# Two attention layers with 16 and 8 heads: the first head's masks beside the projection, masks in pairs, drains over two banks, two wide tiles

## The edit

- L0: the compares of tiles 0 to 9 of the first head are made between the value copies of the projection (`EARLY` 3 becomes 10), and their masks between the conversions of the adjacency. The adjacency slots are moved out of the place of mask tiles 0 to 7. The scores are stored from ACT's queue and not from SyncE's.
- PE begins the first unit of each layer with the first part of the value table (before: with all three parts); in L0 it waits for the last projection copy only ahead of bank 4.
- Both layers: one DVE instruction makes the masks of two tiles (`PAIR` 2), one makes two second masks, one drains two banks. The places of the drains, the normalising and the table building in the unit move. The compares of DVE stand after the masks.
- L0: wide tiles 0 and 1 in place of 0, 4, 8 and 12; DVE compares tiles 5 and 13 in place of 6 and 13; the loop body holds 4 units in place of 2.

```diff
@@ -28,18 +28,19 @@
 PARTS = 3
 UNITS = 16
 FREED0 = 8
-AHEAD = 3
-
-
-NORM_AT = (5, 7, 9, 10)
-THR_AT, HIGH_AT, MIDDLE_AT, BUILD_AT = 3, 10, 13, (3, 11, 14)
+AHEAD = 4
+PAIR = 2
+
+
+NORM_AT = (6, 8, 10, 12)
+THR_AT, HIGH_AT, MIDDLE_AT, BUILD_AT = 0, 10, 13, (4, 10, 14)
 X1_LAG = 7
 BANKS = 8
 
 FIRST_PARTS = (slice(0, T // 2), slice(T // 2, T - 2), slice(T - 2, T))
 FIRST_SHARES = len(FIRST_PARTS)
-EARLY = 3
 ADJ_SLOTS = 4
+ADJ_TILE = 8
 MASKS0 = 2 * T
 BIG = 2.0 ** 80
 SIGNS = 0x80808080
...
-L0 = Layer("l0", 16, 2, (6, 13), tuple(range(0, T, 4)), (8, 4))
-L1 = Layer("l1", 8, 4, (), (), (8, 8))
+L0 = Layer("l0", 16, 4, (5, 13), (0, 1), (8, 4), 10)
+L1 = Layer("l1", 8, 4, (), (), (8, 8), 4)
 LAYERS = (L0, L1)
 
 
@@ -241,22 +243,22 @@
             return ab[:, 0:T * 2 * lay.H].rearrange("p (t c) -> p t c", t=T)
 
         def adj_slot(s):
-            o = (1 + s) * N if s < 3 else PACK0 // 4 + T * L0.TILE
+            o = (2 * N, 3 * N, ROW0 // 4 + N, PACK0 // 4 + T * L0.TILE)[s]
             return flat[:, o:o + N]
...
-        def firsts(lay, t):
-            return flat.bitcast(f8)[:, t * lay.W:(t + 1) * lay.W]
-
-        def seconds(lay, s, t):
+        def firsts(lay, t, tiles=1):
+            return flat.bitcast(f8)[:, t * lay.W:(t + tiles) * lay.W]
+
+        def seconds(lay, s, t, tiles=1):
             use = (len(lay.split_tiles) * s + lay.split_tiles.index(t)) % lay.SECOND
             if use >= lay.OWN_SECOND:
                 o = (use - lay.OWN_SECOND) * lay.W
-                return w_proj[:, 1, :, :].rearrange("p k n -> p (k n)").bitcast(f8)[:, o:o + lay.W]
+                return w_proj[:, 1, :, :].rearrange("p k n -> p (k n)").bitcast(f8)[:, o:o + tiles * lay.W]
             o = SECOND_AT[lay.name] + use * lay.W
-            return flat.bitcast(f8)[:, o:o + lay.W]
+            return flat.bitcast(f8)[:, o:o + tiles * lay.W]
 
         def row(lay, slot):
             o = ROW_AT[lay.name] // 4 + slot * lay.W
...
@@ -349,12 +354,11 @@
                     sp.wait_ge(adj_made, t - ADJ_SLOTS + 1)
                 sp.dma_start(adj_slot(t % ADJ_SLOTS), adjT[t * P:(t + 1) * P, :])\
                     .then_inc(adj_in_done[t % ADJ_SLOTS], 16)
-                if t == 3:
-                    store_rows(L0)
-                if t == 11:
+                if t == 7:
                     sp.wait_ge(S["l0", "a_rows_out"], 64)
                     load_row(L0, 0, 0)
-            sp.wait_ge(S["l0", "ab_ready"], 1)
+
+            sp.wait_ge(adj_made, T)
             load_row(L0, 0, 1)
             for dst, src in ((b1_sb[:, :], b1), (b2_sb[:, :], b2), (b3_sb[:, :], b3)):
                 sp.dma_start(dst, src).then_inc(const_in, 16)
@@ -458,7 +462,7 @@
                 nc.scalar.activation(parts(L1, slot)[:, tiles, :, 1, :], prod[:, 0:width(tiles)],
                                      ACT.Copy).then_inc(S["l1", "mid_made"], 1)
 
-            def compares(lay, v_left):
+            def compares(lay, v_left, early_share):
 
 
                 n = lay.name
@@ -479,8 +483,6 @@
                 def unit(q, s, done=0):
                     if not done:
                         unit_in(q, s)
-                    elif lay is L0:
-                        act.wait_ge(adj_made, T)
                     share = (lay.pack_slot(s + lay.UH), lay.share(s), lay.SB * q + (s + 1 + FIRST_SHARES))
                     build = lay is L1 and not (isinstance(q, int) and q == lay.Q - 1 and s >= lay.SB - lay.UH)
                     for c in range(done, len(mine)):
@@ -493,19 +495,24 @@
                         if build and mine[c] == MIDDLE_AT:
                             middle(*share)
 
-                early = len([t for t in mine if t < EARLY])
+                early = len([t for t in mine if t < lay.EARLY])
                 def first_parts(i):
                     if lay is L1:
                         high(0, FIRST_PARTS[i], i + 1)
                         middle(0, FIRST_PARTS[i], i + 1)
 
+                done = 0
                 for t in v_left:
-                    c = t - (T - 1 - early)
-                    if c == 0:
+                    here = min(early - done, early_share(t))
+                    if here and not done:
                         first_parts(0)
                         unit_in(0, 0)
-                    if 0 <= c < early:
+                    for c in range(done, done + here):
+                        if lay is L0 and mine[c] == ADJ_TILE:
+
+                            act.wait_ge(adj_made, T)
                         compare(0, 0, c)
+                    done += here
                     copy_v(lay, t)
                     if t == T - 2:
                         first_parts(1)
@@ -518,11 +525,18 @@
                 for s in range(lay.SB):
                     unit(lay.Q - 1, s)
 
-            for t in range(8):
+            for t in range(4):
                 copy_v(L0, t)
+
+            act.wait_ge(S["l0", "scores_copied"], 1)
+            for c in range(4):
+                act.dma_start(rows[0:L0.H, c * 512:(c + 1) * 512], scT[32 * c:32 * c + L0.H, :])\
+                    .then_inc(S["l0", "a_rows_out"], 16)
+            copy_v(L0, 4)
+            copy_v(L0, 5)
             exps(L0)
-            act.wait_ge(S["l0", "a_rows_out"], 64)
-            compares(L0, range(8, T))
+            copy_v(L0, 6)
+            compares(L0, range(7, T), lambda t: 2 if t == 7 else 1)
 
 
             for t in range(-1, T + X1_LAG):
@@ -550,7 +564,7 @@
             exps(L1)
             act.wait_ge(S["l1", "a_rows_out"], 64)
             act.wait_ge(x1_out, 16 * T)
-            compares(L1, range(11, T))
+            compares(L1, range(11, T), lambda t: (t > 11) + (t == 12))
 
 
             def enc_exp(t):
@@ -734,45 +748,51 @@
                                             255.0, ALU.is_ge, ALU.mult)\
                         .then_inc(S[n, "compare_made"], 1)
 
-                def mask(q, s, t):
-                    if t in mine:
-                        c = mine.index(t)
-                        dve.wait_ge(S[n, "compare_made"], SB * len(mine) * q + (len(mine) * s + c + 1))
-                    else:
-                        c = theirs.index(t)
+                def masks(q, s, t):
+
+                    for u in range(t, t + PAIR):
+                        if u in mine:
+                            c = mine.index(u)
+                            dve.wait_ge(S[n, "compare_made"], SB * len(mine) * q + (len(mine) * s + c + 1))
+                    last = [u for u in range(t, t + PAIR) if u in theirs]
+                    if last:
+                        c = theirs.index(last[-1])
                         dve.wait_ge(S[n, "step_made"], SB * len(theirs) * q + (len(theirs) * s + c + 1))
-                    tile = firsts(lay, t).bitcast(u32)
+                    tiles = firsts(lay, t, PAIR).bitcast(u32).rearrange("p (t n) -> p t n", t=PAIR)
                     nc.vector.scalar_tensor_tensor(
-                        out=tile, in0=tile, scalar=SIGNS, in1=near(lay, s, t).bitcast(u32),
-                        op0=ALU.bitwise_xor, op1=ALU.bitwise_and).then_inc(S[n, "first_made"], 1)
-
-                def second(q, s, t):
+                        out=tiles, in0=tiles, scalar=SIGNS, in1=near_pair(lay, s, t).bitcast(u32),
+                        op0=ALU.bitwise_xor, op1=ALU.bitwise_and).then_inc(S[n, "first_made"], PAIR)
+
+                def seconds_of(q, s, t):
 
                     if t in lay.whole_tiles:
                         return
                     split = lay.split_tiles
-                    back = split.index(t) - lay.SECOND
+                    last = t + PAIR - 1
+                    back = split.index(last) - lay.SECOND
                     if back >= 0:
                         slot_free(dve, dve_gate, lay, q, s + 1, split[back])
                     else:
                         slot_free(dve, dve_gate, lay, q, s, split[back + len(split)])
-                    dve.wait_ge(S[n, "first_made"], T * SB * q + (T * s + t + 1 + MASKS0))
+                    dve.wait_ge(S[n, "first_made"], T * SB * q + (T * s + last + 1 + MASKS0))
                     dve.sem_inc(dve_gate, 1)
-                    nc.vector.tensor_scalar(seconds(lay, s, t).bitcast(u32), firsts(lay, t).bitcast(u32),
+                    nc.vector.tensor_scalar(seconds(lay, s, t, PAIR).bitcast(u32),
+                                            firsts(lay, t, PAIR).bitcast(u32),
                                             SIGNS, 1, ALU.bitwise_and, ALU.logical_shift_right)\
-                        .then_inc(S[n, "second_made"], 1)
+                        .then_inc(S[n, "second_made"], PAIR)
 
                 c = lay.GROUP
                 per = lay.per_bank * 2
 
-                def drain_bank(q, s, b):
-
-                    dve.wait_ge(S[n, "acc_ready"], SB * BANKS * q + (BANKS * s + b + 1))
+                def drain_banks(q, s, b):
+
+                    dve.wait_ge(S[n, "acc_ready"], SB * BANKS * q + (BANKS * s + b + 2))
```

(118 more changed lines are left out.)

## What the kernel has to compute

```python
# L0: 16 heads, DH = 32
seq = (x @ W_seq).reshape(N, H, DH)
score1 = jnp.einsum('nhd,d->hn', seq, a1)
score2 = jnp.einsum('nhd,d->hn', seq, a2)
scores = jax.nn.leaky_relu(score1[:, :, None] + score2[:, None, :], negative_slope=0.2)
scores = scores + (1.0 - adj)[None, :, :] * MASK_VAL
attn = jax.nn.softmax(scores, axis=-1)
hidden = jnp.einsum('hij,jhd->ihd', attn, seq).reshape(N, 512)
x = _layernorm(x + elu(hidden @ W_out + b_out))
# L1: 8 heads, DH = 64: the same attention, then elu, relu(@W1+b1), relu(@W2+b2), relu(@W3+b3), @W4+b4
x = _layernorm(x + L1(x, adj))
```

## Where the time went without the edit

| | us |
|---|---|
| measured time, median of 3 | 1088.79 (1087.15 to 1089.50) |
| profiled execution | 1088.39, span 1086.3 |
| PE busy in the span | 1035.8 (95%) |
| DVE busy | 916.0 (84%) |
| ACT busy | 818.4 (75%) |
| stage 200 to 250 us (L0 units): PE, DVE, ACT busy of 50 | 47.23, 48.33, 50.00 |
| stage 700 to 800 us (L1 units): PE, DVE, ACT busy of 100 | 100.00, 91.41, 85.02 |
| L0 projection: its last copy of values by ACT starts; first mask matmul starts | 70.92; 74.36 |
| L1 projection: its last copy starts; last table part done; first mask matmul starts | 640.05; 646.77; 647.23 |
| adjacency: last of 16 conversions starts | 66.78 |

### Its profile

The page is one execution under the profiler, slowest core; times in us unless marked ns, Lnnn a source line. Parts: engine busy times, 40 slices in busy tenths (PEclk is TensorE's granted clock), DMA queues, the critical chain, the costliest instruction groups (busy, mean ns, idle before and its releaser), DMA issues.

```text
span 1086.3 us, 32694 instructions
## 1 busy us (share of the span) xinstructions
PE 1035.8 (95%) x13096; PEld 889.1 (82%) x13096; DVE 916.0 (84%) x1850; ACT 818.4 (75%) x671; POOL 1.6 (0%) x8
## 2 busy tenths in 40 slices
PE   6989999999999999999999989999999999999996
PEld 2459999999999999999454449999998999998542
DVE  4578999999999999998796357899997999888676
ACT  1269999999999999990344269798887997893451
POOL 0000000000000000000000000000000000000000
PEclk9989999999999999999999999999999999999999
DMA  8851111111111111101621110010000100001422
GB/s 348 358 228 41 41 41 41 41 41 41 42 40 41 41 41 41 41 13 35 180 78 69 51 58 22 21 41 21 21 22 21 41 21 21 31 12 43 114 78 77
DMA packets 21270, 70.62 MB, mean 65 GB/s; under 512 B 2864, under 2 KB 3760, under 8 KB 16656
## 3 DMA queue, kind: packets, MB, share of 16 engines
q1 hardware_dynamic: 20704, 68.37, 17.4%
q10 hardware_dynamic: 432, 0.30, 0.1%
HBM read 60.07 MB, written 8.59 MB: 63 GB/s over the span
## 4 chain that ended last, share of the span: by engine, by line
PE 57%; DVE 19%; issue 12%; DMA 5%; ACT 5%; DVEq 2%; SPq 1%; ACTq 0%
PE psum L1065 37%; DVE arena L745 7%; DMA arena<-adjT 5%; PE psum L1027 5%; PE psum L1135 4%; ACT arena L470 4%; DVE num L771 3%; PE psum L1201 3%; DVE arena L732 2%; PE psum L1178 2%; PE psum L1056 2%; PE psum L1098 2%; DVE arena L761 1%; DVE w_proj L761 1%; PE psum L1060 1%
## 5 line engine op out<-in xcount | busy, mean ns | idle before, releaser
L470 ACT ACTIVATE arena<-arena,thr_unit 128x1024 uint8<-128x1024 f32 (+1 forms) x480 | 693.7, 1532 | 3.4 <-DVE thr_unit L697 3.2
L1065 PE MATMUL psum<-arena 128*128 128x100 bf16 (+1 forms) x8704 | 655.2, 226 | 24.1 <-DVE arena L761 10.3
L1065 PEld LDWEIGHTS psum<-arena 128*128 128x128 fp8e4 x8704 | 604.1, 96 | 29.3 <-issue 28.8
L745 DVE SCALAR_TENSOR_TENSOR arena<-arena,near 128x512 uint32<-128x512 uint32 (+1 forms) x512 | 278.8, 552 | 18.3 <-ACT arena L470 16.1
L1056 PE MATMUL psum<-arena 128*128 128x200 bf16 x1024 | 158.4, 251 | 3.5 <-DVE arena L727 3.5
L1060 PE MATMUL psum<-arena,near 128*128 128x100 bf16 x1024 | 150.2, 207 | 0.0
L1065 PE MATMUL psum<-arena,w_proj 128*128 128x100 bf16 x1536 | 145.5, 206 | 0.0
L761 DVE TENSOR_SCALAR arena<-arena 128x256 uint32<-128x256 uint32 (+1 forms) x352 | 115.3, 327 | 30.7 <-DVE arena L745 3.8
L771 DVE TENSOR_REDUCE num<-psum 128x132 f32<-128x396 f32 (+1 forms) x256 | 127.7, 561 | 7.4 <-PE psum L1065 7.4
L1027 PE MATMUL psum<-w_proj,feat 128*128 128x512 f32 x256 | 114.5, 603 | 7.4 <-DMA w_proj<-w_seq 7.4
L1065 PEld LDWEIGHTS psum<-arena,w_proj 128*128 128x128 fp8e4 x1536 | 107.9, 95 | 0.0
(11 more groups left out here) (78 smaller groups left out, 580.4 us busy)
## 6 DMA issues: line engine op xcount, KB each, us to landing
arena<-adjT SPq DMA_DIRECT2D x16, 1024.0 KB, 11.1
arena<-rows SPq DMA_DIRECT2D x16, 1024.0 KB, 4.7
arena<-rows SPq DMA_DIRECT2D x16, 512.0 KB, 3.7
arena<-x SPq DMA_DIRECT2D x16, 256.0 KB, 2.8
x_keep<-arena SPq DMA_DIRECT2D x16, 256.0 KB, 2.1
arena<-x_keep SPq DMA_DIRECT2D x16, 256.0 KB, 2.8
out<-arena SPq DMA_DIRECT2D x16, 256.0 KB, 2.1
feat<-xT SPq DMA_DIRECT2D x3, 1024.0 KB, 14.0
```

What stands on the lines that cost most here:

```text
L470: nc.scalar.activation(firsts(lay, t).bitcast(u8), row(lay, s % 2), ACT.Identity, bias=thr_unit[:, s % 2, 0, t:t + 1], scale=BIG)\
L745: nc.vector.scalar_tensor_tensor(out=tile, in0=tile, scalar=SIGNS, in1=near(lay, s, t).bitcast(u32), op0=ALU.bitwise_xor, op1=ALU.bitwise_ ...
L1065: last = nc.tensor.matmul(bank_out(lay, it, m, m + 1), tiles[m][:, at], src[:, m, :], start=(first and i == 0), stop=(t == T - 1), skip_gr ...
```

## Timing with the edit

The edit saved 2.7% of the run time.

The changed kernel takes 1058.71 us (1057.32 to 1059.00, 4 runs) against 1088.05 us: a ratio of 0.9728, with a 95% interval of 0.9712 to 0.9743. The 1088.05 us are the median of four runs, 1087.15 to 1089.50. That is 29.3 us less, where 19.8 us less was forecast, and it lies 1.3 us under the range. The profiled executions took 1088.39 and 1057.32 us, 31.1 us apart; the second is 1.4 us under its kernel's median, so differences read from the two traces add up to more than 29.3 us.

What follows compares the result with a forecast made beforehand. DVE was taken to set L0's pace (27.25 us a unit), with ACT's 26.5 us the limit after the change and L1 bound by PE. Sum: 1088.8 - 19 (L0) - 1 (L1) = 1069 us, range 1060 to 1080 us.

Steps and rivals of the forecast that it cites:

- The limit moves from the vector to the scalar engine: First layer: DVE's unit falls by about 1.6 us to 25.7 us, so ACT's 26.5 us a unit becomes the limit.
- The fill behind the compares: End of first layer: masks, last PE block and drain follow ACT's last compare by 7 us.
- The start of the unbroken compares: First layer: ACT's unbroken stream starts at 73.6 us with 215 compares left, after the last adjacency conversion (66.78 us).
- The second layer: Bound by PE, which starts before the whole table; about 2 of 6 us remain; net gain 1 us.
- the 1 us put for later drains and pairs: Second layer: later drains and masks in pairs may cost 1 us.
- Two wide tiles and not four: First layer: two more second masks cost DVE 0.1 us net; PE needs less with two wide tiles fewer.
- The strongest way to the other side: Paired instructions hold back PE; L1 units stall 1 us each, L0 stays at 27.3 us: 1093 us; chance of slower 0.02.

## Review

### Why the prediction was right on the limit, and too small in the start of the compares and in the second layer

The main cause of the 29.3 us is in the first layer. Before, the vector engine needed 27.3 to 27.6 us for each head (unit) and set the pace, although the scalar engine was never idle. With masks, second masks and drains in pairs, the vector engine falls under the scalar engine's 14 compares of 1.894 us, 26.5 us a head, and these compares also end earlier. With the pairs alone undone the kernel took 1091.66 us, 33 us more. With the early compares alone cut from ten tiles to two it took 1071.70 us, 13.0 us more. From one head's drains to the next it is 26.5 us in every kernel with pairs, whatever else was changed, and 27.7 or 28.6 us in the two without.

In the two traces the last head's first drain comes 25.6 us earlier (508.03 to 482.48 us). Of these, 14.4 us are the earlier end of the last compare (490.23 to 475.80 us): six compares more lie ahead of the scalar engine's unbroken stream, 11.4 us, and the stream starts 2.8 us earlier. The other 11.1 us are the lag of the drain behind that compare, in which the vector engine's slower pace had piled up. The forecast of 1069 us was 10 us too high, outside its range: the start of the scalar engine's compares was mis-sized by 5.0 us, the second layer by 4.0 us, and 1 us was lost in rounding; both steps are told below.

Not tried alone were the new places of the drains, the normalising and the table building, and the matrix engine's earlier start in the first layer.

**The limit moves from the vector to the scalar engine: right.** A head of the vector engine was put at 25.7 us. In the trace it is 25.4 us in the head after a pause, where the engine catches up, and about 25.5 us in the others (26.5 us less a wait of about 1 us for a compare). The prediction's 27.25 us for the kernel before were an average that holds the shorter way to the last drain, 23.8 us; from head to head it was 27.3 and 27.6 us. The terms hold too: a pair of masks takes 1.14 us from start to start against 2 x 0.60 us, eight banks in four drains 3.57 us against 3.81 us. The Trainium skill says in "VectorE: DVE Perf Modes", section "The TRN2 errata", that vector instructions carry a fixed cost each, which many small tiles pay once per tile. The trace agrees: 0.06 us saved for each two masks joined.

**The fill behind the compares: right.** The last drains were put 7 us behind the last compare of the layer; it is 6.7 us (475.80 to 482.48 us), where before it was 17.8 us.

**The start of the unbroken compares: the first step that failed, 5.0 us.** The scalar engine's unbroken stream was put at 73.6 us and came at 68.63 us, because the last adjacency conversion, for which the compare of tile 8 waits, was left where it stood (66.78 us). It begins near 62 us now. Before, the queue that loads the adjacency also held the four stores of the scores, and its wait for the scores kept tile 4 from being issued. That queue before and then in the changed kernel:

```profile
28.10 1.74 SPq L326 DMA_DIRECT2D rows<-arena  x4
29.89 16.11 SPq L350 DMA_DIRECT2D arena<-adjT  x8
```

```profile
3.58 26.05 SPq L355 DMA_DIRECT2D arena<-adjT  x8
```

In the changed kernel nothing stands between the first eight loads, and tile 4's is issued at 22.39 us in place of 29.89 us. The conversions of the kernel before and then of the changed one, from tile 3 on:

```profile
28.70 1.23 DVE L667 TENSOR_SCALAR near<-arena 128x2048 uint8<-128x2048 f32 x1 [0.63 <-DMA arena<-adjT]
...
36.95 1.23 DVE L667 TENSOR_SCALAR near<-arena 128x2048 uint8<-128x2048 f32 x1 [3.20 <-DMA arena<-adjT]
```

```profile
28.03 1.23 DVE L681 TENSOR_SCALAR near<-arena 128x2048 uint8<-128x2048 f32 x1 [0.66 <-DMA arena<-adjT]
...
34.17 3.62 DVE L681 TENSOR_SCALAR near<-arena 128x2048 uint8<-128x2048 f32 x3
39.05 1.23 DVE L681 TENSOR_SCALAR near<-arena 128x2048 uint8<-128x2048 f32 x1 [1.27 <-DMA arena<-adjT]
```

Tiles arrive every 2.49 us, so by an estimate counted back from tile 7, converted at 39.05 us, tile 4 was there by 31.6 us; before it was converted at 36.95 us. The diff moved the stores to the scalar engine's queue, and the prediction gave that no price. With the stores back on the old queue the kernel took 1062.52 us, 3.8 us more, and the compare that waits for the last conversion stood 3.8 us later. What the other 1.2 us are stays open; they are of the size by which that compare differs between two traces of the same first layer (63.30 and 64.74 us). All in all the first layer gave 25.7 us (its closing normalisation starts at 484.57 us in place of 510.25 us) and not 19 us: 5.0 us of the 6.7 us between are this start, and 1 us was taken off in rounding, as the 481 us for the end of the compares and the 7 us behind them make 488 us and the sum went by 489 us.

**The second layer: the second step that failed, put at 1 us and measured at 5.0 us** (last projection matmul to last mask matmul, 354.8 to 349.8 us). The 1 us was 2 us left of a gap read as 6 us, less 1 us for later drains and pairs. The gap ahead of the first mask matmul was read as 6 us, from a copy at 640.05 us. That copy, entered in the table before as the last, is tile 14's; the last one is this:

```profile
643.49 0.60 ACT L447 ACTIVATE vals<-psum 128x512 f32<-128x512 f32 x1 [0.19 <-PE psum L1027]
```

The gap from the projection is 3.8 us. It became 1.7 us and a wait of 0.93 us for the second masks of tile 4, a gain of 1.1 us: that wait was foreseen. Not foreseen were two other gains. The matmuls take 347.1 us in place of 348.7 us, 1.6 us less, because the clock no longer falls: before, the granted clock was 0.84 over 647 to 657 us behind the idle of 3.8 us; after the idle of 1.7 us it stays at 1.00. With the wait for the whole table put back the idle was 4.56 us, the clock 0.83 over the next stretch, and the kernel took 1061.82 us. The Trainium skill, in "TensorE: Matmul & The Clock Gate", Part 1, has the array at half its clock after idleness until it has been busy again. The traces agree: a drop to the 1.2 GHz level stands behind the idles of 3.8 and 4.56 us, and none behind that of 1.7 us.

The other gain is 2.3 us: in the middle of the second layer before the change, matrix work starved in three places (1.02, 0.91 and 0.37 us) behind a pause of 3.92 us of the vector engine:

```profile
820.12 0.42 DVE L745 SCALAR_TENSOR_TENSOR arena<-arena,near 128x256 uint32<-128x256 uint32 x1 [3.92 <-ACT arena L470]
```

The pause stands where the loop jumps back. The changed kernel has it too, 2.99 us long, but the matrix engine does not stop, so the 1 us put for later drains and pairs was not lost either; in the kernel without pairs (pause 3.44 us) it stops for 0.2 us at most. So it is not the pairs that keep it fed. Which part of the new order does was not tried, and that cause stays open.

**Two wide tiles and not four: right that the exchange does not set the pace.** For a wide tile the vector engine makes no second mask and the matrix engine does a wider matmul. The prediction had two wide tiles fewer cost the vector engine 0.1 us and ease the matrix engine. With four wide tiles again the kernel took 1060.97 us, 2.3 us more, and from head to head it was 26.5 us as with two (25.8 to 26.0 us in the first three). Without pairs, four wide tiles were 10.1 us faster than two: fewer wide tiles give matrix time back for vector time, and that costs nothing only where the vector engine has slack.

**The strongest way to the other side, pairs that hold the matrix engine back, did not come about.** In the units of the first layer the matrix engine waited for drains only, 21.2 us in 12 waits, and those of the second layer hold one wait for masks, 0.93 us; the scalar engine was never blocked.

### What to carry to other kernels

Where two engines are both near 100% in a stage, find out which runs ahead of the other: count its work from the first to the last instruction (26.5 us a head for the scalar engine against 27.3 to 27.6 us for the vector engine), and see how far behind the other ends (17.8 us). Saving on the slower one gives only the distance to the second, and what starts the second one earlier is then worth its full length. Look through the queue that feeds a stage for waits that have nothing to do with it: one wait for the scores in the adjacency's queue cost 3.8 us at the end of the program.

### What the runs showed of the hardware

- In loops with a body of four heads or half heads, the vector engine pauses at the one jump back, with no releaser shown or behind a compare long done: 3.83 us without pairs, 3.98 us without pairs and with four wide tiles, 3.92 us in the second layer of the kernel before, 2.59 and 2.99 us in the two layers of the changed kernel. In these five places the records of its sequencer stop for 3.8 to 4.1 us behind the branch. In the first layer of the kernel before, with a body of two heads, they stop for 0.3 us at each of five jumps back, and the engine never waited over 0.2 us between 100 and 450 us. The long pause did not come at every such jump: in the second layer of the kernel with pairs and four wide tiles the records stop for 0.3 us. The Trainium skill, in "Runtime: NRT & Kernel Launch", section "Instruction fetch mechanics", tells of a stall for fetching instructions where a taken branch leaves the part of the program that is loaded; that fits these rows, but no run isolates it.
- Such a pause costs its length where the vector engine is the limit (32.5 us in place of 28.6 us between two heads' drains without pairs) and nothing where it has slack (28.1 us, then 25.4 us, around 26.5 us in the changed kernel).
- The granted clock fell behind the matrix engine's long waits and not behind its short ones. In the first layer of the changed kernel it was 1.00 behind waits of 1.7 us and 0.66 over 275 to 280 us, at the one wait of 3.24 us; in the kernel before it was 0.69 over 74 to 84 us behind a wait of 3.48 us. Without pairs, with waits of 2.4 to 2.9 us once a head, it was 0.96 and 0.87 over 250 to 270 us, around a wait of 2.87 us. The time that this cost is shown in the second layer alone, where the matrix engine is the limit: 1.2 and 1.6 us for one such drop.
